# A recurrent graph network on one core: adjacency counts held as three bytes to a word instead of two halves, and every leg expanded from them

### Which function is being tuned?

```python
def step(h, _):
    messages = h[col] @ W_msg.T + b_msg                     # col = dst
    agg = segment_sum(messages, row, num_segments=3125)     # row = src
    gi = agg @ W_ih.T + b_ih
    gh = h @ W_hh.T + b_hh
    i_r, i_z, i_n = split(gi, 3); h_r, h_z, h_n = split(gh, 3)
    r = sigmoid(i_r + h_r); z = sigmoid(i_z + h_z)
    n = tanh(i_n + r * h_n)
    return (1.0 - z) * n + z * h, None
h, _ = scan(step, x, None, length=5)
x = layernorm(x + h)
```

### Which lines change?

One word of `A` holds three counts, one in each byte (base 256). Each one-hot of a column has 132 words instead of 392 numbers, and its value is 1, 256 or 65536 according to the plane of the node (`valT`, made by an exponential); TensorE sums the three planes in one number. Groups of 16 go in pairs (100 instead of 196 groups), with five 128-edge columns and one key one-hot of the same size to a pair (six slots, as for the two groups before). ScalarE copies one pair's counts in one instruction, as integers; two DMAs per pair lay them out. All of `A` has to be cast from bytes now: in step 0 by ScalarE (three casts per tile) and, for the seventh leg, by VectorE; in steps 1 to 4 by GpSimd (9 of 13 pieces of a leg) and ScalarE (4 of 13) through a ring of ten slots. Nodes stand in natural order; `x` is loaded once and kept in `y`, results are written over it. The preparation of the keys has fewer instructions, on 2x320 instead of 2x384 columns, and 9 of the 13 message units of step 0 move into the counting.

```diff
-WIN = 384
-PAIR = 2
-RING = 3
-SLOTS = 4
+PLANES = 3
+WIN = 320
+COLS = 5
+KEYS = 6
+HOTS = 3
+STAGED = 8
+SLOTS = 10
+SPREAD_AT, USE_AT = 7, 9
+GATES_AT = 6
+BY_ACT = (2, 5, 8, 11)
...
# SyncE
-                for k in range(KT - 1):
-                    sp.wait_ge(count_kept, GT * (k + 1))
-                    for r in range(RANGES):
-                        sp.dma_start(A_words[:, k, r * HB:(r + 1) * HB],
-                                     stage[r * GROUP:(r + 1) * GROUP, k % 2, :, :]).then_inc(stored[k % 2], 16)
...
+                for p in range(PAIRS):
+                    k, q = divmod(p, PT)
+                    sp.wait_ge(count_kept, p + 1)
+                    for side in range(2):
+                        row = side * P // 2 + q * GROUP
+                        sp.dma_start(A[row:row + GROUP, k, :].rearrange("c (r w) -> c r w", r=RANGES),
+                                     stage[:, p % STAGED, side % len(sides(p)), :]).then_inc(stored[k % 2], 16)
...
# GpSimd, steps 1 to 4
+                pool.wait_ge(first_made, LEGS)
+                for at_piece in SEQUENCE:
+                    if at_piece[2] in BY_ACT:
+                        continue
+                    if slot_free(at_piece):
+                        pool.wait_ge(*slot_free(at_piece))
+                    for to, data in expansions(at_piece):
+                        last = nc.gpsimd.tensor_copy(to, data)
+                    last.then_inc(made_by_pool, 1)
...
# TensorE, counting
+                    for side in sides(p):
+                        pe.wait_ge(hots_ready, hots(p, side))
+                        for n, c in enumerate(COLS_OF[side]):
+                            mm = pe.matmul(PS[:, COUNT_BANKS[p % 2], side * CW:(side + 1) * CW],
+                                           hot_key[:, p % HOTS, :, 3 * side + n], hot_row[:, p % HOTS, c, :],
+                                           start=(n == 0), stop=(n == 2))
...
# TensorE, a piece of a leg
+                    pe.wait_ge(*MADE[at_piece])
+                    for k in range(2 * e, 2 * e + width(e)):
                         last = 1 if k == KT - 1 else 2
                         for part in range(last):
-                            mm = pe.matmul(PS[:, AGG_BANKS[(t * len(LEGS) + b) % 2], 0:RW], parts[:, k, part, :], moving,
...
+                            mm = pe.matmul(PS[:, AGG_BANKS[(t * LEGS + b) % 2], 0:LW], parts[:, k, part, :],
+                                           ring[:, SLOT_OF[at_piece] % SLOTS, k % 2, :],
+                                           start=(k == 0 and part == 0), stop=(k == KT - 1))
...
# ScalarE, counting and step 0
-                    nc.scalar.activation(stage_high[:, k % 2, q, :], PS[:, COUNT_BANKS[g % 2], 0:HB], ACT.Copy)
-                    nc.scalar.activation(stage_low[:, k % 2, q, :], PS[:, COUNT_BANKS[g % 2], HB:RB],
+                    if k >= 2 and q == 0:
+                        act.wait_ge(stored[k % 2], landed(k - 2))
+                    act.wait_ge(counted, p + 1)
+                    n = len(sides(p))
+                    nc.scalar.activation(stage[:, p % STAGED, 0:n, :],
+                                         PS[:, COUNT_BANKS[p % 2], 0:n * CW].rearrange("p (s w) -> p s w", s=n),
                                          ACT.Copy).then_inc(count_kept, 1)
...
+                    if i == 0:
+                        act.wait_ge(stored[k % 2], landed(k))
+                        if k >= 2:
+                            act.wait_ge(spread_used, (LEGS - 1) * (k - 1))
+                    nc.scalar.activation(spread[:, k % 2, lo:lo + z - w], A_bytes[:, k, w:z, a], ACT.Copy).then_inc(spread_made, 1)
...
# ScalarE, a leg of steps 1 to 4 (its own pieces stand between the work of the leg before)
+                    if before[0]:
+                        keep_agg(*before)
...
+                    expand(t, b, BY_ACT[1])
...
+                    if before[0]:
+                        sigmoids(*before)
+                    expand(t, b, BY_ACT[2])
+                    if before[0]:
+                        candidate(*before)
...
+                    expand(t, b, BY_ACT[3])
...
+                    if b < LEGS - 1:
+                        expand(t, b + 1, BY_ACT[0])
+                    elif not last:
+                        expand(t + 1, 0, BY_ACT[0])
...
# VectorE, counting
+                    nc.vector.tensor_tensor(hot_key[:, p % HOTS, :, :], iota_key,
+                                            keyT[:, p, :].unsqueeze(1).to_broadcast([P, P, KEYS]), ALU.is_equal)
+                    for side in sides(p):
+                        for c in (COLS_OF[0], COLS_OF[1][1:])[side]:
+                            n = c * PAIRS + p
+                            last = nc.vector.tensor_scalar(hot_row[:, p % HOTS, c, :], iota_row, rowT[:, n:n + 1],
+                                                           valT[:, n:n + 1], ALU.is_equal, ALU.mult)
+                        last.then_inc(hots_ready, 1)
...
+                    nc.vector.tensor_copy(late[:, k % LATE, :], A_bytes[:, k, w:z, a]).then_inc(late_made, 1)
```

More of the change, by code:

```diff
@@ L106, in gnn_kernel, with __init__, next @@
-        parts = at("parts", [P, KT, 2, H], F32R, AT_PARTS)
+            end[0] = max(end[0], offset + lines(size))
+            return nc.alloc_sbuf_tensor_at(name, shape, dt, offset=ARENA + offset)
+        class Row:
+            def __init__(self, offset):
+                self.offset = offset
+            def next(self, name, shape, dt):
+                size = 2 if dt == BF16 else 4
+                for n in shape[1:]:
+                    size *= n
+                tensor = at(name, shape, dt, self.offset)
+                self.offset += lines(size)
+                return tensor
@@ L119, in gnn_kernel @@
[L119 to L129, removed]
@@ new lines, in gnn_kernel, with work @@
+        late = at("late", [P, LATE, LW], F32R, AT_HOTS)
+        assert LATE * LW * 4 <= counting.offset - AT_HOTS
+        later = Row(AT_WORK)
+        ring = later.next("ring", [P, SLOTS, 2, LW], F32R)
+        def work(name):
+            return later.next(name, [P, LW], F32)[:, :]
+        gate_r, pre_n, cand = work("gate_r"), work("pre_n"), work("cand")
+        diff = pre_n
+        gate_z = [work("gate_z0"), work("gate_z1")]
+        agg = [work("agg0"), work("agg1")]
+        apart = Row(max(later.offset, counting.offset))
@@ L228, in like @@
[L228 to L237, removed]
-        dst_in, x_in, w_in, b_in = (sem(n) for n in ("dst_in", "x_in", "w_in", "b_in"))
-        tail_zeroed, zeroed, consts_made = sem("tail_zeroed"), sem("zeroed"), sem("consts_made")
@@ new lines, in last_tile, with sides, hots, landed @@
+        def last_tile(nodes, tiles):
+            return nodes[(KT - 1) * P:N, :], tiles[0:TAIL, KT - 1, :]
+        COLS_OF = ((0, 1, 2), (2, 3, 4))
+        def sides(p):
+            return range(2 if p < FULL_PAIRS else 1)
+        def hots(p, side):
+            return (2 * p + side if p < FULL_PAIRS else FULL_PAIRS + p) + 1
+        def landed(k):
+            return 16 * GT * (k // 2 + 1)
+        SPREADS = tuple(segments(0, WIDE))
+        SPREAD_FOR = tuple(max(i for i, s in enumerate(SPREADS) if s[3] < (j + 1) * LW) + 1 for j in range(LEGS - 1))
@@ new lines, in slot_free, with expansions @@
+        def slot_free(at_piece):
+            n = SLOT_OF[at_piece]
+            return USED[SEQUENCE[n - SLOTS]] if n >= SLOTS else None
+        def expansions(at_piece):
+            t, b, e = at_piece
+            for a, w, z, lo in segments(b * LW, (b + 1) * LW):
+                o = lo - b * LW
+                yield (ring[:, SLOT_OF[at_piece] % SLOTS, 0:width(e), o:o + z - w],
+                       A_bytes[:, tiles_of(e), w:z, a])
+        ENDS = [0] + [min((b + 1) * LW // P, KT) for b in range(LEGS - 1)] + [KT]
@@ L345, in msg32, with rows @@
+        QUADS = tuple(range(ENDS[b], ENDS[b + 1]) for b in range(LEGS))
+        RES_DONE = tuple(ENDS[1:])
+        assert all(len(q) <= 4 for q in QUADS)
+        def rows(k):
+            return KLAST if k == KT - 1 else P
         def msg32(t, i):
-            buffer = msg32_first[:, :, :, :] if t == 0 else msg32_later
+            buffer = msg32_first if t == 0 else msg32_later
             return buffer[:, (t * UNITS + i) % 2, :, :]
         def msg_bank(t, i):
-            return MSG_BANKS[(t * UNITS + i) % 2]
+            return (MSG_BANKS_FIRST if t == 0 else MSG_BANKS)[(t * UNITS + i) % 2]
@@ L355, in _ @@
         def _(sp):
-            sp.dma_start(dst_rows[0:DR, :], dst_2d).then_inc(dst_in, 16)
+            with nc.allow_non_contiguous_dma(reason="the first edge of each row, 125 numbers"):
+                sp.dma_start(first_dst, dst_2d[:, 0:1]).then_inc(dst_in, 16)
+            for a, z in ((0, 6), (6, 12)):
+                nodes, tiles = by_tile(x, y, a, z)
+                sp.dma_start(tiles, nodes).then_inc(x_in[0], 16)
+            sp.wait_ge(rows_in, 32)
+            for a, z in ((12, 18), (18, KT - 1)):
```

(241 more changed lines are left out.)

1031 lines of the change are left out of this document (412 added, 619 removed).

### Where does the old version spend its time?

One profiled execution on the slowest core, in us unless ns is written; L12 is line 12 of the kernel. 1 busy time (PEld: TensorE's weight loads), 2 busy tenths in 40 slices (PEclk: granted clock), 3 DMA queues, 4 the chain that ended last, 5 costly groups with the idle time before them and its releaser, 6 DMA issues.

```text
span 751.4 us, 9234 instructions
## 1 busy us (share of the span) xinstructions
PE 677.0 (90%) x3067; PEld 497.7 (66%) x3067; DVE 448.7 (60%) x1219; ACT 269.2 (36%) x696; POOL 209.7 (28%) x257
## 2 busy tenths in 40 slices
PE   2358999999999998999999999999999999999980
PEld 1244565656566755887777887877878778778750
DVE  1789999999998477334256233355234263244457
ACT  1236787878786333211122111132111132121221
POOL 3100000000002202425372523471523661432731
PEclk9679999999999999999999999999999999999995
DMA  7103666666566100000000000000000000220002
GB/s 141 32 1 59 114 106 111 108 107 113 103 116 110 34 0 1 1 0 1 1 0 1 1 0 1 1 0 2 1 0 1 0 2 0 52 34 1 1 14 74
DMA packets 41080, 27.16 MB, mean 36 GB/s; under 512 B 5102, under 2 KB 40798, under 8 KB 41030
## 3 DMA queue, kind: packets, MB, share of 16 engines
q1 hardware_dynamic: 37190, 24.40, 18.3%
q10 hardware_dynamic: 3328, 1.18, 0.7%
q0 software_dynamic: 512, 0.94, 0.5%
HBM read 4.84 MB, written 1.60 MB: 9 GB/s over the span
## 4 chain that ended last, share of the span: by engine, by line
PE 61%; DVE 30%; POOL 4%; DMA 2%; issue 1%; ACT 1%; DVEq 0%
PE PS L682 34%; DVE hot_row L1080 18%; PE PS L657 7%; PE PS L658 7%; DVE hot_key L1074 6%; PE PS L665 4%; PE PS L664 4%; POOL ring L469 3%; PE PS L511 3%; PE PS L584 2%; DMA row_of<-in_dst,small 1%; DMA dst_rows<-in_dst 1%; DVE msg_first L941 1%; DVE parts L951 0%; DVE final L999 0%
## 5 line engine op out<-in xcount | busy, mean ns | idle before, releaser
L469 POOL CAST ring<-A 128x896 fp32r<-128x896 uint16 (+1 forms) x156 | 151.1, 1008 | 212.3 <-PE PS L682 170.4
L682 PE MATMUL PS<-ring,parts 128*128 128x448 f32 x784 | 178.7, 378 | 1.6 <-POOL ring L469 1.1
L682 PEld LDWEIGHTS PS<-ring,parts 128*128 128x128 f32 x784 | 144.5, 188 | 24.4 <-issue 8.5
L576 PE MATMUL PS<-hot_row,hot_key 128*128 128x392 f16 x588 | 135.6, 346 | 16.7 <-DVE hot_row L1080 16.4
L1080 DVE TENSOR_SCALAR hot_row<-iota_row,rowT 128x392 f16<-128x392 f16 x588 | 149.2, 366 | 0.0
L1114 DVE SCALAR_TENSOR_TENSOR pre_n<-PS,small,gate_r 128x448 f32<-128x448 f32 x35 | 23.9, 684 | 207.1 <-PE PS L665 207.0
L682 PE MATMUL PS<-A,parts 128*128 128x448 f32 x588 | 131.9, 375 | 0.0
L682 PEld LDWEIGHTS PS<-A,parts 128*128 128x128 f32 x588 | 109.3, 188 | 13.0 <-issue 4.3
L576 PEld LDWEIGHTS PS<-hot_row,hot_key 128*128 128x128 f16 x588 | 58.5, 132 | 73.6 <-DVE hot_row L1080 46.0
L824 ACT ACTIVATE stage<-PS 128x196 bf16<-128x196 f32 x196 | 79.1, 404 | 41.7 <-PE PS L576 41.4
L865 ACT ACTIVATE gate_r<-PS,small 128x448 f32<-128x448 f32 x35 | 22.2, 635 | 181.5 <-PE PS L658 181.5
(11 more groups left out here) (125 smaller groups left out, 668.5 us busy)
## 6 DMA issues: line engine op xcount, KB each, us to landing
A<-stage SPq DMA_DIRECT2D x192, 98.0 KB, 2.8
x_nodes<-in_x SPq DMA_DIRECT2D x8, 192.0 KB
final<-in_x SPq DMA_DIRECT2D x8, 192.0 KB
out<-final SPq DMA_DIRECT2D x10, 64.0 KB, 2.5
out<-final ACTq DMA_DIRECT2D x10, 64.0 KB, 2.5
A<-stage SPq DMA_DIRECT2D x8, 49.0 KB, 2.2
A<-A SPq DMA_DIRECT2D x1, 392.0 KB, 3.6
out<-final SPq DMA_DIRECT2D x8, 32.0 KB, 1.9
```

The costliest lines, as they stand in the source:

```text
L469: nc.gpsimd.tensor_copy(piece_out(t, b, e), A_low[:, tiles_of(e), lo:lo + RW]).then_inc(ring_made, 1)
L576: mm = pe.matmul(PS[:, COUNT_BANKS[g % 2], 0:RB], hot_key[:, g // PAIR % 2, :, g % PAIR * CHUNKS + c], hot_row[:, g % RING, c, :], start=( ...
L682: mm = pe.matmul(PS[:, AGG_BANKS[(t * len(LEGS) + b) % 2], 0:RW], parts[:, k, part, :], moving, start=(e == 0 and k == tiles.start and par ...
```

### How long did it take before?

| | |
|---|---|
| median of 3 runs | 755.08 us (754.55 to 755.2) |
| the profiled execution's own time, and its span | 753.17 us, 751.4 us |
| busy share of the span: TensorE, VectorE, ScalarE, GpSimd | 90%, 60%, 36%, 28% |
| chain that ended last, by engine | TensorE 61%, VectorE 30%, GpSimd 4%, DMA 2% |
| of it hot_row (L1080), hot_key (L1074) | 18%, 6% |
| DMA packets, MB moved | 41080, 27.16 |

### What happened to the run time?

The edit saved 7.0% of the run time.

| | before | after |
|---|---|---|
| median | 755.32 us | 703.19 us (701.33 to 704.23) |
| ratio | | 0.9304, 95% interval 0.9288 to 0.932 |
| profiled execution: time, span | 753.17, 751.4 us | 699.15, 697.2 us |
| busy: TensorE, VectorE, ScalarE, GpSimd | 90%, 60%, 36%, 28% | 91%, 55%, 46%, 37% |
| hot_row and hot_key, share of the chain | 18% and 6% | 16% and 6% |

The change makes the kernel 52 us faster.

What follows compares the result with a forecast made beforehand. VectorE's one-hots were taken to bound the counting (SyncE's DMA issue after the change), then TensorE the steps. Savings of 42 + 4 + 16 + 6 + 7 = 75 us led to 680 us, range 654 to 707.

Steps and rivals of the forecast that it cites:

- the 75 us in the sum: Whole kernel: total forecast saving, 42 counting, 4 behind it, 16 preparation, 6 steps and 7 end.
- A row one-hot at an estimated 0.15 us: Counting on VectorE: each narrowed row one-hot costs 0.15 us instead of 0.23, so a pair costs VectorE 1.2 us.
- The counting 42 us shorter: Counting of edges: 100 pairs take about 140 us instead of 182.
- SyncE's issue as the limit of the counting, 0.69 us a transfer: Counting: SyncE issues two DMAs per pair at about 0.69 us each, so a pair takes 1.38 us, not 1.2.
- 16 us from the preparation: Between the last window's arrival and the first long one-hots: half of 33 us goes, with fewer instructions and messages moved out.
- GpSimd and ScalarE keep pace with casting everything: Steps: GpSimd's nine pieces take 10.2 us inside a 14.58 us leg, ScalarE takes four; TensorE stays the limit.
- The strongest way to a slower kernel: Steps: ScalarE delivers pieces late, 3 us lost in each of 28 legs, about 764 us; chance of slower 0.05.
- 6 us from the steps: Steps: legs that waited for GpSimd give back about 1.5 us a step, 6 us in all.
- 7 us at the end: End behind the last gates, 25 us long: loses some 7 us, since fewer tiles are left for it.
- 4 behind the counting: Work behind the counting: shrinks by about 4 us.

### Why was the prediction right in direction and range, and where its sum was off?

The main cause of the 52 us: VectorE, which sets the counting of edges, begins it 28.2 us sooner (27.7 instead of 55.9 us) and needs 18.9 us less for it, since it makes five row one-hots of 0.225 us for two groups instead of six of 0.232. With the sixth put back and all else as changed, the kernel took 723.3 instead of 703.2 us. The narrower one-hots brought little by themselves: written 392 columns wide again, the five cost 0.335 us more a pair (32.5 us in the kernel), but the second operation, which the three planes need, takes 0.305 of that back (24.7 us in the kernel). Steps 1 to 4, 57% of the span before, gained nothing.

- **The time**: 680 us was forecast, in a range of 654 to 707; it was 703.2. Of the 75 us in the sum 52 came.
- **A row one-hot at an estimated 0.15 us: this is the term that failed.** It took 0.225. The estimate lay halfway between a third of the old price and all of it, as if about half of the price went with the columns and the second operation were free. The half was nearly right, the second operation was not free. Measured by three widths and forms: 0.26 ns a column, and a fixed 0.130 us with one operation, 0.191 with two. Without the second operation the one-hot took 0.164 us and the kernel 678.5 us: of the 0.075 us that the estimate missed, 0.061 are this operation. That 678.5 lies so near the forecast of 680 is in part luck, because the preparation brought 12 us more than its term, and the steps, the stretch behind the counting and the end together 10 us less than theirs. The Trainium skill, "VectorE: DVE Perf Modes", in the section on the errata of SBUF-source operations, says that VectorE pays a fixed cost per instruction beside its columns, 58 cycles in the table, and gives `tensor_scalar` on 16-bit data four columns a cycle in its tier table. By this an estimate for 132 columns is 91 cycles at 0.96 GHz, 0.095 us. The same section adds that the table is too low and that the fixed part of one long copy measured about 150 cycles; by that the estimate is 0.19 us. The trace agrees on the columns (0.26 ns is four a cycle) and on a fixed part, but from one instruction to the next it measures 0.130 us for that part with one operation and 0.191 with two, and the measurement decides.
- **The counting 42 us shorter**: 18.9 (18.0 from the first to the last row one-hot). The pair's period is 1.59 us, not 1.38, and nine message units lie in its first pairs, each with 0.66 us of VectorE's time (periods of 2.25 us).
- **SyncE's issue as the limit of the counting, 0.69 us a transfer**: 0.64 us, and it was not reached, since VectorE stayed slower. With the second operation taken out, its 1.28 us a pair and VectorE's 1.29 lay level, and the chain of waits went through the transfers.
- **16 us from the preparation**: 28.2 by the first one-hots. The windows of edges land 6.5 us sooner (16.2 against 22.7), the key arithmetic takes 4.9 instead of 18.4 us up to the transposes, and messages and turned tiles have moved behind. The first two are read from the chains; neither was put back alone. The last part was mostly a move: with them in front again the one-hots begin 13 us later, but the kernel takes only 4.9 us more.
- **GpSimd and ScalarE keep pace with casting everything**: right. A cast of 896 bytes took GpSimd 1.03 us, nine of them 9.3 us in a leg of 14.43. Even with all 13 pieces on GpSimd the kernel took 702.5 us. The strongest way to a slower kernel, ScalarE's pieces coming late, showed only as six waits of TensorE, 1.1 us the longest and 3.0 in all.
- **6 us from the steps**: none came (+1.1 us in the profiled executions). The term took GpSimd's stretches in the chain before for idle time of TensorE, but TensorE had waited at most 4.4 us for GpSimd in the whole kernel, and up to 3.0 us of waits for ScalarE's pieces came in their place. The legs gave back 0.15 us each (14.43 for 14.58), but two message units had been put ahead of the last gates of a step, where the states that they need are not ready; TensorE waited some 2.5 us at each of three step ends. With them put behind the gates again the kernel took 694.5 us, 8.7 less: 4.7 us in the span of the profiled executions, and the rest probably falls of the granted clock behind the wait, as the traces that keep it show them. The forecast had no term for this order of the messages.
- **7 us at the end, 4 behind the counting**: 5.8, and 1.5 (2.5 from the last row one-hot on).

### What carries over to other kernels?

Before an instruction is made narrower, split its price into columns and fixed part by two of its widths: here about four fifths of a 132-column one-hot with one operation were fixed (0.130 of 0.164 us), and the second operation that the narrow form needed added 0.061 us to each, so that what the columns saved was nearly spent again and the gain was the instruction left out. Work that is moved under a stage still costs its time there if the engine that does it is that stage's limit: here a start 13.0 us sooner was worth 4.9. A link of one engine in a chain of waits is not another engine's idle time: look for that in the waits. And an operation put earlier in an in-order queue waits for its input there and holds up all that stands behind it: look where its input is made, not where the queue has room.

### What was not expected of the hardware?

- A second operation with a per-partition scalar added 0.061 us to a VectorE instruction of 132 columns (0.225 against 0.164) and left the price of a column at 0.26 ns. Whether the operation or its scalar costs this was not tried.
- An idle time of TensorE of 2.2 to 2.5 us amid the steps was followed at one or two of the three step ends, in five of the six traces that have it, by a fall of the granted clock, 0.57 to 0.73 in the lowest 4 us; without the idle time the clock stayed at 1.00 there in the trace.
- The 49 matmuls of a leg took 9.92 us in most legs of the changed kernel and 10.07 in the kernel before; with all pieces cast by GpSimd they took 9.92 in two of the steps and 10.11 in another (10.11 at a granted clock of 1.00, like the 9.92). Why was not settled.
